# One ring of seven PSUM banks, in TensorE's order, for the outputs of a causal attention stage

### Which function is being tuned?

```python
scores = jnp.einsum('bhqd,bhkd->bhqk', Q, K) / SCALE
idx = _rel_idx(s)                      # clip(key - query, -256, 256) + 256
rel_k = pek[idx]
scores = scores + jnp.einsum('bhqd,qkd->bhqk', Q, rel_k) / SCALE
causal = jnp.tril(jnp.ones((s, s), dtype=bool))
scores = jnp.where(causal[None, None], scores, -jnp.inf)
attn = jax.nn.softmax(scores, axis=-1)
out = jnp.einsum('bhqk,bhkd->bhqd', attn, V)
rel_v = pev[idx]
out = out + jnp.einsum('bhqk,qkd->bhqd', attn, rel_v)
```

### What does the change do?

The four tiles `ca_ps_rw`, `ca_ps_s`, `ca_ps_f`, `ca_ps_p` (seven banks, each tile with waits of its own) become one tile `ca_ps` of seven banks. Every output of TensorE other than the value products takes the next bank, in the order in which TensorE makes them; a turn has 224 of them, 32 for each bank. Two semaphores for each bank, `bank_full` and `bank_read`, take the place of those by purpose. A step's order changes too: TensorE transposes the probabilities at the head of the step in place of its end, and VectorE and ScalarE copy them ahead of the scores and far blocks; ScalarE copies the spread maxima after its first far block in place of its last.

```diff
+    BANKS = 7
+    def ring_uses(n, valid):
+        m, j, jw = n - LAGS["turn"], pair_at(n, "relate", valid), pair_at(n, "turn_w", valid)
+        spread, back = group_at(n, "spread", valid), group_at(n, "turn_o", valid)
+        chunks, fars = chunks_at(n, valid), fars_at(n, valid)
+        uses = [("relate", j)] * (j is not None) + [("turn_w", jw)] * (jw is not None) + [("turn", m)] * valid(m)
+        for c in range(max(1, chunks, len(fars))):
+            uses += [("score", n, c)] * (c < chunks)
+            uses += [("far",) + fars[c][:2]] if c < len(fars) else []
+            if c == 0:
+                uses += [("spread", spread)] * (spread is not None) + [("turn_o", back)] * (back is not None)
+        return uses
+    def ring_table(steps, valid, start):
+        uses = [use for n in steps for use in ring_uses(n, valid)]
+        return {use: ((start + x) % BANKS, (start + x) // BANKS + 1) for x, use in enumerate(uses)}
...
-        ps_rw = s.ps("ps_rw", [P, 2, MAX_REL])
-        ps_s = s.ps("ps_s", [P, S_BANKS, GROUP])
-        ps_f = s.ps("ps_f", [P, F_BANKS, GROUP])
-        ps_p = s.ps("ps_p", [P, GROUP])
+        ps = s.ps("ps", [P, BANKS, GROUP])
...
+            def bank_free(bank, count):
+                if not isinstance(count, int) or count > 1:
+                    pe.wait_ge(bank_read[bank], count - 1)
...
-                pe.wait_ge(score_out[bank], count - 1)
-                nc.tensor.matmul(ps_s[:, bank, 0:keys], qs[0:STACK, k, i * P:(i + 1) * P], ks[0:STACK, k, k0:k0 + keys],
-                                 start=True, stop=True).then_inc(scored[bank], 1)
+                bank_free(bank, count)
+                nc.tensor.matmul(ps[:, bank, 0:keys], qs[0:STACK, k, i * P:(i + 1) * P], ks[0:STACK, k, k0:k0 + keys],
+                                 start=True, stop=True).then_inc(bank_full[bank], 1)
...
                 if n == 0:
-                    pe.wait_ge(turned_out, units(t, 4 * g + 3))
+                    for u in range(4):
+                        bank, count = ring(t, "turn", 4 * g + u)
+                        pe.wait_ge(bank_read[bank], count)
...
                 if jw is not None:
-                    turn_w(t, n, jw, valid)
+                    turn_w(t, jw)
+                if valid(m):
+                    turn_near(t, m)
...
                 for what in weighs:
                     weigh(t, *what, valid)
-                if valid(m):
-                    turn_near(t, m, n, valid)
-                for what in first_weighs:
-                    weigh(t, *what, valid)
```

More of the change, by code:

```diff
@@ L1209, in quarter @@
         return items[len(items) * s // 4:len(items) * (s + 1) // 4]
[L1212 to L1223, removed]
     PT_AT = [sum(4 * j + 4 for j in range(gi)) for gi in range(GPH + 1)]
@@ L1285, in group_at, with fars_at, chunks_at, ring @@
         return m // 4 if m % 4 == 3 and valid(m) else None
+    def fars_at(n, valid):
+        for part in range(4):
+            g = group_at(n, "far", valid, part)
+            if g is not None:
+                return [(g, b, q0) for b, q0 in quarter(far_blocks(g % GPH), part)]
+        return []
+    def chunks_at(n, valid):
+        return len(far_chunks(n % UNITS_HEAD)) + 1 if n >= 0 and valid(n) else 0
+    BANKS = 7
[13 more added lines that the diff above has]
+        return {use: ((start + x) % BANKS, (start + x) // BANKS + 1) for x, use in enumerate(uses)}
+    ring_first = ring_table(range(-LEAD, UNITS), lambda m: m >= 0, 0)
+    ring_body = ring_table(range(UNITS), lambda m: True, len(ring_first))
+    BANK_USES = len(ring_body) // BANKS
+    assert len(ring_body) == BANK_USES * BANKS
+    ring_last = ring_table(range(UNITS + TAIL), lambda m: m < UNITS, len(ring_first) + (turns - 2) * len(ring_body))
+    PERIOD = {"relate": PAIRS, "turn_w": PAIRS, "turn": UNITS, "score": UNITS, "far": GROUPS, "spread": GROUPS, "turn_o": GROUPS}
+    def ring(t, what, at, *piece):
+        key, earlier = (what, at, *piece), (what, at + PERIOD[what], *piece)
+        if isinstance(t, int) and t == 0:
+            return ring_first[key]
+        if isinstance(t, int) and key in ring_last:
+            return ring_last[key]
+        bank, use = ring_body[key if key in ring_body else earlier]
+        return bank, t * BANK_USES + (use - BANK_USES * (1 if key in ring_body else 2))
     with Stage(nc, name) as s:
@@ L1323, in causal_stage @@
         expd = s.sems("expd", SLOTS)
[L1324 to L1327, removed]
+        r_stored, bias_loaded, p_stored, w_loaded = (
+            s.sems(n, PAIR_SLOTS) for n in ("r_stored", "bias_loaded", "p_stored", "w_loaded"))
+        bank_full, bank_read = s.sems("bank_full", BANKS), s.sems("bank_read", BANKS)
         pv_done, o_done = s.sems("pv_done", HEADS), s.sems("o_done", HEADS)
-        (r_done, neg_done, neg_split, spread_done, spread_out, turned, turned_out, w_out, o_out, o_back, o_summed,
-         inverted) = (s.sem(n) for n in ("r_done", "neg_done", "neg_split", "spread_done", "spread_out", "turned",
-                                         "turned_out", "w_out", "o_out", "o_back", "o_summed", "inverted"))
+        neg_done, neg_split, o_out, inverted = (s.sem(n) for n in ("neg_done", "neg_split", "o_out", "inverted"))
         att_v = att.rearrange("(b i p) (h d) -> b p i h d", b=B, p=P, d=DH)
@@ L1350, in copy_turned @@
             blocks = min(i + 1, 3)
+            bank, count = ring(t, "turn", m)
             group_read(engine, t, g, valid)
-            engine.wait_ge(turned, units(t, m))
+            engine.wait_ge(bank_full[bank], count)
             b0 = PT_AT[g % GPH] + i + 1 - blocks
-            copy(pt[:, b0:b0 + blocks, (i % 4) * P:(i % 4 + 1) * P], ps_p[:, 0:blocks * P].rearrange("p (b q) -> p b q", q=P))\
-                .then_inc(turned_out, 1)
+            copy(pt[:, b0:b0 + blocks, (i % 4) * P:(i % 4 + 1) * P], ps[:, bank, 0:blocks * P].rearrange("p (b q) -> p b q", q=P))\
+                .then_inc(bank_read[bank], 1)
         def copy_w(engine, copy, t, j, valid):
@@ L1360, in copy_w @@
             group_read(engine, t, g, valid)
-            engine.wait_ge(w_turned[j % PAIR_SLOTS], pair_use(t, j))
+            bank, count = ring(t, "turn_w", j)
+            engine.wait_ge(bank_full[bank], count)
             copy(wt[:, g % GPH, :, (j % 2) * 2 * P:(j % 2 + 1) * 2 * P].rearrange("p k (u q) -> p u k q", u=2),
-                 ps_rw[:, :, :].rearrange("p u (k q) -> p u k q", k=2)).then_inc(w_out, 1)
+                 ps[:, bank, :].rearrange("p (u k q) -> p u k q", u=2, k=2)).then_inc(bank_read[bank], 1)
         def copy_spread(engine, copy, t, g):
-            engine.wait_ge(spread_done, groups(t, g))
+            bank, count = ring(t, "spread", g)
+            engine.wait_ge(bank_full[bank], count)
             gi = g % GPH
-            copy(qs[MAX_ROW:ROWS, head_of(g), gi * GROUP:(gi + 1) * GROUP], ps_p[MAX_ROW:ROWS, :]).then_inc(spread_out, 1)
+            copy(qs[MAX_ROW:ROWS, head_of(g), gi * GROUP:(gi + 1) * GROUP], ps[MAX_ROW:ROWS, bank, :])\
+                .then_inc(bank_read[bank], 1)
         def copy_o(engine, copy, t, g):
@@ L1430, in store_r @@
                     reused = not (first and j < PAIR_SLOTS)
-                    wait_both((r_out[sl], cnt[c + 1]), *[(bias_loaded[sl], cnt16[c])] * reused)
+                    bank, count = ring(t, "relate", j)
+                    wait_both((bank_read[bank], count), *[(bias_loaded[sl], cnt16[c])] * reused)
                     sp.dma_start(bias_rows[sl, :, :, P:P + MAX_REL], r_sb[:, sl, :, :]).then_inc(r_stored[sl], 16)
@@ L1496, in turn @@
                                 for b in (4 * (GPH - 1) - 1, 4 * (GPH - 1)):
-                                    bank, place = far_at[k * GPH + GPH - 1, b]
-                                    over.append((far_done[bank], (t - 1 if prev else t) * F_USES[bank] + (place + 1)))
+                                    bank, count = ring(t, "far", k * GPH + GPH - 1 - (GROUPS if prev else 0), b)
+                                    over.append((bank_full[bank], count))
                                 wait_both(*over)
@@ L1552, in score_chunk @@
                 far = far_chunks(i)
-                bank, count = score_bank(t, m, c)
+                bank, count = ring(t, "score", m, c)
                 if c < len(far):
-                    dve.wait_ge(scored[bank], count)
-                    nc.vector.tensor_reduce(top[:, m % 2, c:c + 1], ps_s[:, bank, 0:far[c][1]], AX.X, ALU.max)\
-                        .then_inc(score_out[bank], 1)
+                    dve.wait_ge(bank_full[bank], count)
+                    nc.vector.tensor_reduce(top[:, m % 2, c:c + 1], ps[:, bank, 0:far[c][1]], AX.X, ALU.max)\
+                        .then_inc(bank_read[bank], 1)
                     return
@@ L1561, in score_chunk @@
                 if valid(before):
-                    dve.wait_ge(turned, units(t, before))
+                    turned, times = ring(t, "turn", before)
```

(137 more changed lines are left out.)

38 lines of the change are left out of this document (14 added, 24 removed).

### What does the profiler show before the change?

One profiled execution on the slowest core, in us unless ns is written; L12 is line 12 of the kernel. 1 busy time (PEld: TensorE's weight loads), 2 busy tenths in 40 slices (PEclk: granted clock), 3 DMA queues, 4 the chain that ended last, 5 costly groups with the idle time before them and its releaser, 6 DMA issues. The chain is left out here.

```text
span 3189.2 us, 57166 instructions
## 1 busy us (share of the span) xinstructions
PE 2598.3 (81%) x17253; PEld 1414.3 (44%) x17316; DVE 1785.8 (56%) x5645; ACT 1562.6 (49%) x3228; POOL 105.8 (3%) x110
## 2 busy tenths in 40 slices
PE   7477676999793887888888888888888878869998
PEld 4244354666552433333333333333333333337776
DVE  6366565222173776676676667667667666722222
ACT  3255454333242665565566556565556556533332
POOL 3200000000031000000000000000000000000000
PEclk9788787999896999999999899999999999989999
DMA  6887875311164776776676676676767667651110
GB/s 186 167 102 115 104 115 98 94 40 46 44 193 147 220 217 200 214 208 206 198 219 201 183 220 202 200 212 203 211 192 225 193 197 226 195 143 34 40 26 20
DMA packets 471980, 498.84 MB, mean 156 GB/s; under 512 B 114996, under 2 KB 431848, under 8 KB 471784
## 3 DMA queue, kind: packets, MB, share of 16 engines
q1 hardware_dynamic: 471784, 496.63, 58.4%
HBM read 276.27 MB, written 220.21 MB: 156 GB/s over the span
## 5 line engine op out<-in xcount | busy, mean ns | idle before, releaser
L1556 DVE TENSOR_REDUCE ca_top<-ca_ps_s 128x1 f32<-128x512 f32 (+3 forms) x896 | 503.9, 585 | 211.6 <-PE ca_ps_s L1736 207.9
L1736 PE MATMUL ca_ps_s<-ca_ks,ca_qs 96*128 96x512 bf16 (+3 forms) x1408 | 428.4, 345 | 93.3 <-DVE ca_top L1556 77.6
L1667 ACT ACTIVATE ca_pt<-ca_ps_f 128x512 f32<-128x512 f32 (+3 forms) x896 | 432.1, 521 | 114.9 <-PE ca_ps_f L1772 111.0
L1808 PE MATMUL ca_ps_o<-ca_pt,ca_vh 128*17 128x512 f32 (+3 forms) x2560 | 374.0, 564 | 0.0
L1751 PE MATMUL ca_ps_p<-ca_ident,ca_p 128*128 128x128 f32 x1440 | 279.5, 302 | 113.5 <-ACT ca_qs L1641 82.2
L1751 PEld LDWEIGHTS ca_ps_p<-ca_ident,ca_p 128*128 128x128 f32 x1440 | 160.7, 146 | 426.1 <-issue 297.3
L1772 PE MATMUL ca_ps_f<-ca_qs,ca_ks 99*128 99x512 bf16 (+3 forms) x896 | 300.6, 356 | 51.2 <-ACT ca_pt L1667 47.8
L1681 ACT ACTIVATE ca_p<-ca_p,ca_negtop 128x384 f32<-128x384 f32 (+2 forms) x512 | 301.4, 589 | 18.7 <-DVE ca_negtop L1576 18.7
L1641 ACT ACTIVATE ca_pt<-ca_ps_p 128x384 f32<-128x384 f32 x256 | 125.6, 490 | 358.5 <-PE ca_ps_p L1751 358.1
L1571 DVE CUSTOM_DVE_ANT_0 ca_p<-ca_ps_s,ca_bias 128x384 f32<-128x384 f32 (+2 forms) x512 | 271.0, 529 | 44.7 <-issue 44.2
L1641 ACT ACTIVATE ca_r_sb<-ca_ps_rw 128x512 f32<-128x512 f32 x256 | 151.6, 592 | 212.1 <-PE ca_ps_rw L1709 209.4
(11 more groups left out here) (208 smaller groups left out, 3804.6 us busy)
## 6 DMA issues: line engine op xcount, KB each, us to landing
ca_bias<-bias_rows SPq DMA_DIRECT2D x256, 384.0 KB, 4.3
prob_rows<-ca_p SPq DMA_DIRECT2D x256, 384.0 KB, 4.4
bias_rows<-ca_r_sb SPq DMA_DIRECT2D x256, 256.0 KB, 4.0
ca_w<-prob_rows SPq DMA_DIRECT2D x256, 256.0 KB, 4.0
wa_ks<-qk_a SPq DMA_DIRECT2D x48, 288.0 KB, 19.1
qk_a<-pa_parts SPq DMA_DIRECT2D x32, 384.0 KB, 2.6
wa_qs<-qk_a SPq DMA_DIRECT2D x48, 256.0 KB, 17.1
qk_b<-pb_parts SPq DMA_DIRECT2D x32, 384.0 KB, 2.7
```

The source lines that it names most:

```text
L1556: nc.vector.tensor_reduce(top[:, m % 2, c:c + 1], ps_s[:, bank, 0:far[c][1]], AX.X, ALU.max)\
L1667: nc.scalar.activation(pt[:, PT_AT[g % GPH] + b, q0:GROUP], ps_f[:, bank, q0:GROUP], ACT.Exp)\
L1736: nc.tensor.matmul(ps_s[:, bank, 0:keys], qs[0:STACK, k, i * P:(i + 1) * P], ks[0:STACK, k, k0:k0 + keys], start=True, stop=True).then_inc ...
L1808: done = nc.tensor.matmul(ps_o[ct * CT:ct * CT + DV, q0:GROUP], left, right[:, q0:GROUP], start=n < tiles, stop=n >= len(parts) - tiles, s ...
```

### How fast was the old version?

| | before |
|---|---|
| median time | 3189.51 us |
| profiled execution: its time, its span | 3190.95 us, 3189.2 us |
| granted TensorE clock, mean over the span | 0.926 |
| TensorE busy | 2598.3 us (81%) |
| VectorE busy | 1785.8 us (56%) |
| ScalarE busy | 1562.6 us (49%) |
| score matmuls of the causal stage: in the span, from 1300 to 2600 us | 1408, 1011 |
| DMA | 156 GB/s on average, 498.84 MB |

### What was predicted before the run?

TensorE was taken to pace the causal stage, the only one changed. Gains of 83 us from shared-bank waits and 12 us from score and far bank waits, less about 15 us, made 80 us: 3110 us, between 3040 and 3195.

### What happened to the run time?

Change in run time: -5.0%.

The kernel after takes 3029.45 us (median of four runs, 3022.36 to 3033.07) against 3189.28 us before (four runs in all): a ratio of 0.9497, 95% interval 0.9482 to 0.9513.

A forecast was written before the change was run, and what follows sets the result against it.

The forecast's parts named there:

- TensorE sets the pace, and what can be won is its idle time: Causal stage: TensorE is busy 826.78 of 1,000 us, so its idle sixth can be won, with no work added or removed.
- the outputs that shared one bank: Causal stage: waits among spread maxima and turned probabilities, 166 us, go with separate banks; half, 83 us, counted as gain.
- seven banks hold just the seven outputs of an average step, so they should shrink only a little: Causal stage: waits for a free score or far bank, 120 us, were to give only 12 us.
- The deduction of 15 us for extra waits before the value products: Causal stage: extra waits ahead of the value products were estimated to take back about 15 us of the gain.
- The feared cost: Causal stage: one unread bank stops every output; bank waits up 230 us would give about 3255 us; chance of slower 0.19.

### Why the direction was right and the size was not

**The main cause.** The kernel became 160 us faster where 80 us were forecast, because all outputs of TensorE in the causal stage but the value products draw on one pool of seven banks. With that pool and the old order of the step the kernel took 3057.9 us, with the new order and the old banks 3181.84 us, with both 3029.45 us, and before the change about 3189 us. So the pool makes 4.0 of the 5.0 per cent alone; the order alone makes 0.1, and about 1 per cent once the pool is there. Starting from the new order (about 4 us), pooling five banks for scores and far scores is worth about 73 us, pooling two for the other outputs about 54 us, and joining the two pools about 30 us more.

**Right: TensorE sets the pace, and what can be won is its idle time.** It was forecast that no work is added or removed, so that the gain comes from waits. TensorE's idle time before the stage's matmuls fell from 354.6 to 251.3 us, and the rest of the gain, 64 us of busy time, is the same number of matmuls lying closer together. The clock did not help (0.926 before, 0.920 after).

**Right in kind, high in size as far as was measured: the outputs that shared one bank.** The forecast put the waits among turned probabilities and spread maxima at 166 us over the stage, from a part of it, and counted half of them, 83 us, as gain. The whole trace of before has 82.2 + 27.4 + 44.5 = 154.1 us of them, and the last term, the spread maxima that wait for VectorE's late copy, did not go away with a bank of its own (below). Two pooled banks for these outputs, the relative products and the turned weights, with the old banks for scores, brought 1.7 points of ratio over the new order alone, about 54 us. That pool had two banks only, so it need not be all that these outputs gain in a pool of seven.

**Wrong: "seven banks hold just the seven outputs of an average step, so they should shrink only a little".** This was said of the waits of scores and far scores for a free bank, put at 120 us for the stage, of which 12 us were counted as gain. The whole traces have, before (first two lines) and after (third):

```profile
PE ca_ps_s L1736 <- DVE ca_top L1556: 77.6, 120, 1.5
PE ca_ps_f L1772 <- ACT ca_pt L1667: 47.8, 115, 0.9
...
PE ca_ps L1758 <- DVE ca_top L1577: 8.9, 25, 0.6
```

The scores' 77.6 us for a maximum became 8.9 us (a further 7.4 us are for the near blocks' maxima), and the far scores' 47.8 us for an exponential became none that the trace lists. Pooling five banks for these two kinds alone, three and two before, took the time from 3181.84 to 3111.34 us: 2.3 points of ratio, about 73 us, six times the 12 us. The step compared a number of banks with a mean number of outputs. But the number of banks did not change for these two kinds, and the waits went all the same: in a step the scores of one unit run from one chunk to five, and the far blocks lie elsewhere in the head, so that a fixed split of three and two runs out on one side while the other has a bank free. The trace of before shows this, when the banks in use are counted from each matmul's start to the end of the instruction that reads its output: in 76.4 of the 77.6 us that scores waited a far bank stood free, and in all of the 47.8 us that far scores waited a score bank did.

**Left out: what only the whole ring brings.** The two halves give 4.0 points, one ring over all kinds 4.9. The 0.9 points, about 30 us and by the intervals uncertain by about half of that, were in no term of the forecast; which outputs they come from was not tried. The deduction of 15 us for extra waits before the value products has no counterpart: TensorE was idle ahead of the value products for 3.2 us in all in the trace of after, and nothing is named there that it waited for.

**The feared cost was there and small.** One ring read by two engines can stop on the bank that is read latest. The trace shows it: 13 times a far score waits up to 4.5 us, 44.1 us in all, because VectorE has not yet copied the turned probabilities from the bank that comes next. In the kernel before, the spread maxima waited 44.5 us, 15 times, for such a late copy. The forecast counted this wait among those that a bank of its own takes away; it moved and did not grow.

```profile
PE ca_ps_p L1761 <- DVE ca_pt L1354: 44.5, 15, 4.2
...
PE ca_ps L1789 <- DVE ca_pt L1370: 44.1, 13, 4.5
```

**A wait that is not a price.** After the change TensorE waits 104.3 us for the queries of the next head, where it waited 8.9 us before. When those loads were sent to a tile that nothing reads, the time was 3021.53 us, not measurably less, and the wait for the turned weights' transfers rose from 16.7 to 121.1 us. So the 104.3 us are not what that wait costs. The transfers still ran in that kernel, and what holds TensorE back behind them was not tried.

### What carries over to other kernels?

Where one engine writes many kinds of output into PSUM and is the one that sets the pace, compare a fixed split of the banks with one pool in the writer's order. Here it counted that some kinds waited while other kinds' banks stood free, and not the mean number of outputs for each bank; a trace tells this before anything is changed. Reordering the work around a bank that three kinds share only passed the wait on to another kind here (3181.84 us). And a large new wait in the trace after is not yet a loss: take it away and see whether the time follows.

### What was not expected of the hardware?

VectorE stands still for some microseconds about once a turn, at the copy that opens the turn, and the profile names nothing that it waits for: 62.4 us in 13 stops, the longest 5.9 us, in the kernel after. The line of VectorE's copies of turned probabilities in the groups of after, by shape:

```profile
L1370 DVE COPY ca_pt<-ca_ps 128x384 f32<-128x384 f32 x192 | 106.7, 556 | 114.7 <-issue 62.4 <-PE ca_ps L1767 51.4
```

The stage's loop makes 14 turns, so VectorE jumps back 13 times. Each of the 13 stops lies right behind VectorE's branch at the loop's line: its next instruction starts 3.4 to 5.7 us after the branch, but 0.05 us after it at the end of the loop, where there is no jump. ScalarE's next instruction starts 0.2 us after its own branch. In each stop an 8 KB packet of a DMA queue moves that the profile calls `instruction`; others move at other times. Before the change the like stood at the memset that opened VectorE's turn, 56.4 us in 15 stops, of which 13 were such jumps. It is the late copy for which TensorE's far scores wait 44.1 us: each of the 13 waits ends within 0.1 us of the end of that copy. So the stop goes with the jump; that fetching instructions is what it spends its time on, and why VectorE alone has it, was not tried.
